# A threshold search in ten rounds of seven candidates instead of fifteen of three, with the counting shared by two engines

## What was changed

The search goes by digits of three bits: ten rounds, with seven candidates each. Of these, candidates 1 to 4 are counted by VectorE (`is_ge`, a sum), and 5 to 7 by ScalarE: it takes the sign of (candidate - gate) for each of the 256 gates and sums the signs. A second TensorE product, with a matrix of -0.5, adds them onto a start value of 128 per partition (`GATES // 2` spread over the sum), so that a gate above counts 1, one below 0, and one that is equal a half. VectorE prepares the next round's 64 combinations (8 digits by 8 candidates) while it waits; two operations on 64 elements then give all eight candidates of the next round. One last compare with an exact count closes the search. ScalarE makes one piece of the first expert's high weights in each of the first eight rounds.

The modulated rows are no longer turned back by TensorE and copied by ScalarE: GpSimd multiplies the normalised rows by the scale and adds the shift, in place, 128x2048 elements at a time, as soon as TensorE has read a batch. GpSimd also makes the low parts of the first expert's weights, which were VectorE's.

```diff
-ROUNDS = 5
-BITS = 30
+RADIX, ROUNDS = 8, 10
+GATES = TOKENS * E // P
+EXACT = 4
+SIGNED = RADIX - 1 - EXACT
...
+        next_cand, reached = (region(KK0 + 2560 + RADIX * RADIX * i, RADIX * RADIX).rearrange("p (d o) -> p d o", o=RADIX)
+                              for i in range(2))
...
# GpSimd
+            def h2_rows(b):
+
+                rows = tile_view[:, :, b, 2 * D:3 * D]
+                pool.wait_ge(norm2_ready, 2 * b + 2)
+                pool.wait_ge(h2T_psum, 4 * b + 4)
+                chain.link(nc.gpsimd.tensor_tensor(rows, rows, mod_d[:, b, 2:3, :].to_broadcast(ALL), ALU.mult))
+                nc.gpsimd.tensor_tensor(rows, rows, mod_d[:, b, 1:2, :].to_broadcast(ALL), ALU.add).then_inc(h2_ready, 1)
+
+            pool.wait_ge(mod_d_in, 16 * B)
+            for b in range(B):
+                h2_rows(b)
+            weights_low(0, range(PIECES))
...
# ScalarE
-            def h2_rows(b):
-                for m in range(4):
-                    act.wait_ge(h2_psum, 4 * b + m + 1)
-                    copy(tile_view[:, 2 * m:2 * m + 2, b, 2 * D:3 * D],
-                         ps[:, 6 + m % 2].rearrange("p (t d) -> p t d", t=2)).then_inc(h2_ready, 1)
...
-            for b in range(B):
-                h2_rows(b)
             act.wait_ge(w_in[0], 48)
             act.wait_ge(x2_ready, B)
-            weights_high(0, 0, range(PIECES))
+            nc.scalar.activation(half_ones, group_ones[:], ACT.Copy, scale=-0.5)
+            act.wait_ge(gateT_psum, 1)
+            for n in range(ROUNDS):
+                act.wait_ge(cand_ready, n + 1)
+                for i in range(SIGNED):
+                    d = EXACT + 1 + i
+                    with nc.allow_low_precision(reason="whole numbers up to 256"):
+                        last = nc.scalar.activation(ps[:, 5 + i, 0:256], ps[:, 0, 0:256], ACT.Sign, scale=-1.0,
+                                                    bias=cand[:, d:d + 1].bitcast(F32), accum_out=signs[:, i + 1:i + 2])
+                last.then_inc(signs_ready, 1)
+                if n < PIECES:
+                    weights_high(0, 0, (n,))
...
# VectorE
-            with chain.loop(BITS // 2 // ROUNDS, 4 * ROUNDS) as turn:
-                for i in range(ROUNDS):
-                    n = turn * ROUNDS + i
-
-                    link(tt(cand[:], base[:], accepted[:].to_broadcast([P, 3]), ALU.bitwise_or))
-                    for d in range(3):
-                        last = nc.vector.tensor_scalar(junk[d], gate_l, cand[:, d:d + 1].bitcast(F32), None, ALU.is_ge, ALU.add,
-                                                       accum_out=count[:, d:d + 1])
-                    last.then_inc(count_ready, 1)
-                    link(tt(theta[:], theta[:], accepted[:], ALU.bitwise_or))
-                    tt(base[:], theta[:].to_broadcast([P, 3]), digit_int[:, bass.ds(n * 3 + 3, 3)], ALU.bitwise_or)
-                    dve.wait_ge(count_psum, n + 1)
-
-                    link(nc.vector.scalar_tensor_tensor(reached[:], ps[:, 1, 0:3], float(CAP), cand[:].bitcast(F32),
-                                                        ALU.is_ge, ALU.mult))
-                    link(nc.vector.tensor_reduce(accepted[:].bitcast(F32), reached[:], AX.X, ALU.max))
...
+            for n in range(ROUNDS):
+                for d in range(1, EXACT + 1):
+                    last = nc.vector.tensor_scalar(junk[d - 1], gate_l, cand[:, d:d + 1].bitcast(F32), None, ALU.is_ge, ALU.add,
+                                                   accum_out=count[:, d:d + 1])
+                last.then_inc(count_ready, 1)
+                link(tt(next_cand.bitcast(I32), cand[:].unsqueeze(1).to_broadcast(SQUARE),
+                        digit_int[:, RADIX * (n + 1):RADIX * (n + 2)].unsqueeze(2).to_broadcast(SQUARE), ALU.bitwise_or))
+                dve.wait_ge(count_psum, n + 1)
+
+                link(nc.vector.scalar_tensor_tensor(reached, ps[:, 1, 0:RADIX].unsqueeze(1).to_broadcast(SQUARE), float(CAP),
+                                                    next_cand, ALU.is_ge, ALU.mult))
+                nc.vector.tensor_reduce(cand[:].bitcast(F32), reached, AX.X, ALU.max).then_inc(cand_ready, 1)
+                dve.wait_ge(cand_ready, n + 2)
+
+
+            link(tt(cand[:, 1:2], cand[:, 0:1], digit_int[:, RADIX * (ROUNDS - 1) + 1:RADIX * (ROUNDS - 1) + 2], ALU.add))
+            nc.vector.tensor_scalar(junk[0], gate_l, cand[:, 1:2].bitcast(F32), None, ALU.is_ge, ALU.add,
+                                    accum_out=count[:, 1:2]).then_inc(count_ready, 1)
+            dve.wait_ge(count_psum, ROUNDS + 1)
+            link(nc.vector.scalar_tensor_tensor(reached[:, 0, 0:1], ps[:, 1, 1:2], float(CAP), cand[:, 1:2].bitcast(F32),
+                                                ALU.is_ge, ALU.mult))
+            link(tt(theta[:].bitcast(F32), reached[:, 0, 0:1], cand[:, 0:1].bitcast(F32), ALU.max))
...
             mark_codes(code_0, 0, 0, BLOCKS)
             for c in range(4):
                 mark_lanes(0, c)
-            weights_low(range(PIECES // 2))
             dve.wait_ge(code_psum, 1)
             row_numbers(ps[:, 4, 2 * P:2 * P + BLOCKS], 0, BLOCKS)
             mark_codes(code_of[0], 0, BLOCKS, LISTS)
             for c in range(4):
                 mark_lanes(1, c)
-            weights_low(range(PIECES // 2, PIECES))
...
# TensorE
-            rows_back(0)
             pe.wait_ge(ones_ready, 1)
-            for i in range(BITS // 2):
-                pe.wait_ge(count_ready, i + 1)
-                mm(ps[:, 1, 0:4], group_ones_r, count[:], start=True, stop=True).then_inc(count_psum, 1)
-                rows_back(i + 1)
...
+            for n in range(ROUNDS):
+                pe.wait_ge(count_ready, n + 1)
+                mm(ps[:, 1, 0:RADIX], group_ones_r, count[:], start=True, stop=False)
+                pe.wait_ge(signs_ready, n + 1)
+                mm(ps[:, 1, EXACT:RADIX], half_ones, signs[:], start=False, stop=True).then_inc(count_psum, 1)
```

More of the change, by code:

```diff
@@ L92, in constants @@
         "group_before": (same & (p[:, None] < p[None, :])).astype(np.float32),
-        "digit_int": np.tile(np.append(4 ** np.arange(BITS // 2 - 1, -1, -1)[:, None] * np.arange(1, 4), [0, 0, 0]).astype(np.int32), (P, 1)),
+        "digit_int": np.tile(np.append(RADIX ** np.arange(ROUNDS - 1, -1, -1)[:, None] * np.arange(RADIX), [0] * RADIX).astype(np.int32), (P, 1)),
         "expert_id": np.tile(np.arange(E, dtype=np.float32), (P, 1)),
@@ L207, in adaln_block @@
         ones_l = region(T0 + 1536, 256)
-        junk = [region(T0 + start, 256) for start in (1792, 3072, 3328)]
+        junk = [region(T0 + start, 256) for start in (1024, 1792, 3072, 3328)]
         picked = region(T0 + 2048, 256).rearrange("p (t e) -> p t e", t=TILES)
@@ L255, in adaln_block @@
         sD_sb = sb("sD_sb", [HEADS, 1])
-        digit_int = sb("digit_int_sb", [P, 3 * BITS // 2 + 3], I32)
-        reached = sb("reached", [P, 3])
+        digit_int = sb("digit_int_sb", [P, RADIX * (ROUNDS + 1)], I32)
+        half_ones = arena_r[:, KK0 + 3840:KK0 + 3968]
+        next_cand, reached = (region(KK0 + 2560 + RADIX * RADIX * i, RADIX * RADIX).rearrange("p (d o) -> p d o", o=RADIX)
+                              for i in range(2))
         expert_id = sb("expert_id_sb", [P, E])
@@ L260, in adaln_block @@
         theta = sb("theta", [P, 1], I32)
[L261 to L264, removed]
+        cand = sb("cand", [P, RADIX], I32)
+        count = sb("count", [P, RADIX], F32R)
+        signs = sb("signs", [P, SIGNED + 1], F32R)
         need = sb("need", [P, 1])
@@ L305, in adaln_block @@
         bo_ready, x_ready = sem("bo_ready"), sem("x_ready")
-        shift_ready, norm2_ready, h2_psum, h2_ready, h2T_psum, h2T_ready, logit_psum, logit_ready = (
-            sem(n) for n in ("shift_ready", "norm2_ready", "h2_psum", "h2_ready", "h2T_psum", "h2T_ready",
+        shift_ready, norm2_ready, h2_ready, h2T_psum, h2T_ready, logit_psum, logit_ready = (
+            sem(n) for n in ("shift_ready", "norm2_ready", "h2_ready", "h2T_psum", "h2T_ready",
                              "logit_psum", "logit_ready"))
         ones_ready = sem("ones_ready")
+        cand_ready, signs_ready = sem("cand_ready"), sem("signs_ready")
         centred, exp_done, gate_ready, gateT_psum, count_ready, count_psum, slots_ready, slotT_psum = (
@@ L537, in _ @@
                 sp.wait_ge(gate_ready, b + 1)
-                sp.wait_ge(h2_ready, 4 * b + 4)
+                sp.wait_ge(h2_ready, b + 1)
                 sp.dma_start(row_tiles[b, :, :, D:ROW], tile_view[:, :, b, 2 * D:WIDE]).then_inc(rows_out, 16)
@@ L777, in _ @@
                 exponentials(b)
-            for b in range(B):
-                h2_rows(b)
             act.wait_ge(w_in[0], 48)
             act.wait_ge(x2_ready, B)
-            weights_high(0, 0, range(PIECES))
+            nc.scalar.activation(half_ones, group_ones[:], ACT.Copy, scale=-0.5)
[10 more added lines that the diff above has]
+                    weights_high(0, 0, (n,))
```

(58 more changed lines are left out.)

## The computation

```python
h = _layernorm(x, axis=-1) * (1 + cb) + sb
...
probs = jax.nn.softmax(xf.astype(jnp.float32) @ Wr, axis=-1)
topk_probs, topk_experts = jax.lax.top_k(probs, TOP_K)
cap = max(math.ceil(t * TOP_K * CAP_FACTOR / N_EXPERTS), 1)
for e in range(N_EXPERTS):
    mask = topk_experts == e
    gate = jnp.sum(jnp.where(mask, topk_probs, 0.0), axis=-1)
    has = jnp.any(mask, axis=-1)
    g_masked = jnp.where(has, gate, -jnp.inf)
    vals, idx = jax.lax.top_k(g_masked, cap)
    g = jnp.where(jnp.isfinite(vals), vals, 0.0)
    xe = xf[idx]
    h = jax.nn.relu(xe @ W1[e]) @ W2[e]
    y = y.at[idx].add(g[:, None] * h)
```

## Where the time went without the edit

| | |
|---|---|
| time, median of 3 runs | 1197.06 us (1194.82 to 1197.78) |
| the profiled execution | span 1195.6 us; the profile gives no other time of it |
| GpSimd, 128x512 subtractions of the convolution stage (line 582) | 128 of them, 1479 ns mean |
| busy shares | PE 94%, DVE 69%, POOL 45%, ACT 35% |
| 630 to 640 us | PE 6.03 of 10 us, DVE 7.28, ACT 2.01, POOL 0; granted clock 0.50 |
| 640 to 660 us | PE 10.18 of 20 us, DVE 16.45, ACT 4.18, POOL 0; granted clock 0.50 |
| 660 to 680 us | PE 11.57 of 20 us, DVE 16.66, ACT 4.92, POOL 0; granted clock 0.50 |
| 680 to 700 us | PE 6.18 of 20 us, DVE 17.07, ACT 4.86, POOL 0.81; granted clock 0.59 |

### Profiler output for the unedited kernel

How to read it: one execution, slowest core, us unless ns; L and a number is a source line. 1 busy time by engine, 2 the same in 40 slices (tenths; PEclk the granted TensorE clock), 3 DMA queues, 4 the chain that set the end, 5 groups by cost and what they waited for, 6 DMA issues and landing times.

```text
span 1195.6 us, 17036 instructions
## 1 busy us (share of the span) xinstructions
PE 1119.0 (94%) x5796; PEld 968.9 (81%) x5796; DVE 819.0 (69%) x1535; ACT 421.2 (35%) x765; POOL 543.6 (45%) x403
## 2 busy tenths in 40 slices
PE   8999999999999999999985549999999999999996
PEld 6877888888888888887874338889898989899896
DVE  5578999589999999998577785444454445444543
ACT  5321132233333233331572302534343444444332
POOL 3201000477777777772000042666565656575722
PEclk9999999999999999999885559999999999999999
DMA  7110012442110011102441322744535354534322
GB/s 269 36 36 12 19 47 45 145 138 69 33 33 30 26 32 33 33 22 71 141 147 37 109 80 28 217 121 84 124 82 130 90 129 97 117 58 81 63 35 27
DMA packets 73841, 93.34 MB, mean 78 GB/s; under 512 B 5780, under 2 KB 61844, under 8 KB 73800
## 3 DMA queue, kind: packets, MB, share of 16 engines
q1 hardware_dynamic: 55784, 60.95, 16.5%
q0 software_dynamic: 18016, 31.86, 13.8%
HBM read 65.28 MB, written 23.31 MB: 74 GB/s over the span
## 4 chain that ended last, share of the span: by engine, by line
PE 74%; issue 12%; DVE 7%; ACT 2%; DMA 2%; POOL 2%; SPq 0%; DVEq 0%; POOLq 0%; ACTq 0%
PE ps L1482 28%; PE ps L1630 18%; PE ps L1646 12%; PE ps L1647 6%; PE ps L1393 3%; PE ps L1510 2%; DVE arena L1178 1%; PE ps L1612 1%; DVE arena_rounded L830 1%; DMA qkv<-in_w 1%; POOL hT_low L568 1%; PE ps L1533 1%; ACT qkv L736 1%; DMA arena<-in_w_qkv 1%; PE ps L1358 1%
## 5 line engine op out<-in xcount | busy, mean ns | idle before, releaser
L1630 PE MATMUL ps<-arena_rounded,w_high 128*128 128x384 f32 (+1 forms) x768 | 210.6, 355 | 2.1 <-DVE arena_rounded L830 2.1
L582 POOL TENSOR_TENSOR kv_low<-arena,kv_high 128x512 fp32r<-128x512 f32 x128 | 185.6, 1479 | 41.1 <-ACT kv_high L634 41.1
L1482 PE MATMUL ps<-kv_high,toep_high 128*128 128x512 f32 (+1 forms) x512 | 193.1, 377 | 1.0 <-POOL kv_low L582 1.0
L1482 PE MATMUL ps<-kv_low,toep_high 128*128 128x512 f32 (+1 forms) x512 | 193.1, 377 | 0.0
L1482 PE MATMUL ps<-kv_high,toep_low 128*128 128x512 f32 (+1 forms) x512 | 192.4, 376 | 0.0
L1296 DVE SCALAR_TENSOR_TENSOR hidden_low<-ps,hidden_high 128x384 fp32r<-128x384 f32 (+1 forms) x192 | 115.6, 602 | 99.2 <-ACT hidden_high L799 98.9
L606 POOL DMA_INDIRECT out<-arena x80 | 126.2, 1578 | 105.3 <-DVE arena L830 98.1
L595 POOL DMA_INDIRECT qkv<-row_scratch,arena x80 | 82.7, 1034 | 176.4 <-DVE arena L1250 150.4
L1630 PEld LDWEIGHTS ps<-arena_rounded,w_high 128*128 128x128 f32 x768 | 140.1, 189 | 13.2 <-issue 2.5
L799 ACT ACTIVATE hidden_high<-ps 128x384 fp32r<-128x384 f32 (+1 forms) x192 | 101.3, 528 | 125.9 <-PE ps L1630 125.9
L830 DVE TENSOR_TENSOR arena<-qkv 128x512 f32 (+1 forms) x128 | 133.3, 1099 | 5.7 <-DMA qkv<-arena 5.5
(11 more groups left out here) (201 smaller groups left out, 1947.7 us busy)
## 6 DMA issues: line engine op xcount, KB each, us to landing
arena<-ssm_scratch SPq DMA_DIRECT2D x32, 320.0 KB, 3.3
qkv<-in_w SPq DMA_DIRECT2D x16, 512.0 KB, 5.1
qkv<-in_w SPq DMA_DIRECT2D x8, 1024.0 KB, 8.8
arena<-in_u SPq DMA_DIRECT2D x7, 1024.0 KB, 6.2
row_scratch<-qkv SPq DMA_DIRECT2D x4, 1056.0 KB, 4.6
qkv<-arena SPq DMA_DIRECT2D x32, 128.0 KB, 2.4
row_scratch<-arena SPq DMA_DIRECT2D x4, 1024.0 KB, 6.4
out<-qkv SPq DMA_DIRECT2D x4, 1024.0 KB, 9.2
```

Of the source, the lines that this page charges most:

```text
L582: nc.gpsimd.tensor_tensor(kv_parts[s][1][:, quarter], kv_flat[s][:, quarter], kv_parts[s][0][:, quarter].bitcast(F32), ALU.subtract).then_ ...
L1482: last = mm(ps[:, 4 * s + g, (lo - 2 * g) * B * 64:BANK], toep_parts[s][a][:, o * P:(o + 1) * P], kv_parts[s][x][:, src], start=n == 0 and ...
L1630: last = mm(ps[:, f % 4, 0:width], w1_parts[q][a][:, dc * F + f * P:dc * F + (f + 1) * P], xeT_parts[x][dc][:, 0:width], start=dc == 0 and ...
```

## Forecast, written ahead of the run

VectorE was taken to bound the kernel where the change acts. Saving 5.5 us in the search and 0.9 behind it, less 1.5 for GpSimd's interference, gave 4.9 us less: 1192.2 us, range 1188.0 to 1197.0.

## On the chip

Change in run time: +0.39%.

The changed kernel took 1202.09 us (median of 7 runs, 1200.43 to 1203.65) against 1197.06 us before: a ratio of 1.0039, 95% interval 1.0027 to 1.0050. It is slower by 5.0 us, where 4.9 us less had been forecast.

A forecast was written before the change was run, and what follows sets the result against it.

The forecast's parts named there:

- The search: Search rounds: ten at 2.9 us and an exact one of 1.5 make 30.5 us instead of 36.0, saving 5.5.
- Behind the search: After the search: VectorE loses 2.49 us of low weight parts, of which about 0.9 us had delayed the row numbers.
- the price of GpSimd's work for the routing: Token routing: GpSimd's eight operations of nearly 6 us slow VectorE's operations on two SBUF operands, costing 1.5 us.
- The rival that came near the number: Search and routing: signs of 0.75 us, search 36.5, routing slowed by 3 us, about 1200 us; slower overall had 0.09.
- the second engine, its hand-overs and the wider rounds eat the search's gain: Search: the experiments' counter-theory that the new search or its hand-overs cost, time staying near 1202 us; no chance given.

## Afterwards

### Why the prediction was wrong

Forecast were 1192.2 us, and it took 1202.1. The main cause: the modulation of the rows was put on GpSimd as eight operations of 2048 elements per partition, 4.5 us each, and while one ran, the next VectorE operation with two operands in SBUF didn't end before it. The routing of the tokens is a chain of such short operations, and it ended about 11 us later; the faster search gave 4.9 us back. With GpSimd's operations cut to 8 elements, and all else of the change left, the kernel took 1190.8 us instead of 1202.1.

- **The search** was foreseen at 30.5 us and took 31.1, with 2.95 us a round against 2.9. This step was right. ScalarE's signs ended 0.2 us ahead of VectorE's counts, so moving three of seven candidates to ScalarE cost no wait. With the new search alone, rows and low weight parts as before, the kernel took 1190.4 us against 1197.2, a gain of 6.8 us (interval 4.8 to 8.7), where the search's own is 4.9. In the profiles the routing, the same code, ran 1.9 us faster there, at a granted clock of 0.83 instead of 0.66 from 585 to 595 us. The clock of that stretch is known for one execution of each kernel only, so whether it explains the medians too is not shown.
- **Behind the search** 0.9 us was foreseen from the low weight parts that left VectorE, and 0.6 us came (35.17 us instead of 35.75; with the parts still on VectorE and only the search new, 35.68).
- **The step that failed is the price of GpSimd's work for the routing**: "The routing's are short (64 elements), and the large ones have slack; I take 1.5 us." It was 11.2 us by the two profiles, and 12.1 by the times when the rows alone were moved to GpSimd in the old kernel (1209.3 us). I had read a mean, 1.10 us for a 128x512 VectorE operation where such operations follow each other every 0.62 us undisturbed, as a slower rate, and scaled it down with the number of elements. It was a mixture: some operations ran at full speed, others stood still until GpSimd's operation of 1.3 to 1.6 us had ended. In the trace of before one of them began at 367.65 us, while GpSimd worked from 367.26 to 368.88, and ended at 369.42, after 1.77 us. The cost of a hold doesn't scale with the VectorE operation but with the GpSimd one, and that grew from 512 to 2048 elements (to 4.5 us, where nearly 6 had been forecast).
- **The rival that came near the number did so by luck.** It gave about 1200 us, by signs of 0.75 us each, a search of 36.5 us and a routing slowed by 3 us. The signs took 0.45, the search 31.1, and the routing lost 11.2.

The trace of before had shown it, in the view that gives the shortest, the median and the longest of a group instead of its mean (ns):

```profile
L830 DVE TENSOR_TENSOR arena<-qkv x128: 675/686/1785, 217.5 to 542.4; 128x512 f32 x120, 128x512 f32<-128x512 f32 x8
```

A median of 686 ns beside a mean of 1099 and a longest of 1785 is not an engine at 60% of its rate; it is one that sometimes waits.

How the holds make 11 us: three of the long ones (4.12, 4.45 and 4.54 us instead of about 0.23) lie behind the last residual addition, 12.4 us more than undisturbed. There VectorE had once waited 3.95 us for ScalarE's exponentials, and that wait vanished into the first hold; a hold of 0.85 us adds 0.7. The stretch from that addition to the first compare grew by 9.2 us (27.5 to 36.7). The stretch ahead of it holds the other two. That of 4.22 us had 2.0 us of slack to swallow part of it, and the stretch grew by 2.0 (36.3 to 38.3). That of 4.02 us, in the routing of the first batch, cost nothing: VectorE waits for TensorE's products behind it (7.92 us before, 4.95 after), and the third batch's residual addition came no later behind the second's (18.98 us, 18.93 before; at the higher granted clock 17.31 us with the rows alone moved to GpSimd, 17.32 with GpSimd's operations cut to 8 elements).

The hold works per instruction. With the same elements in pieces of 256 (0.69 us each) the kernel took 1197.4 us: a held operation lasted about one piece, but there were more of them. So short pieces soften it and don't cure it; VectorE's chain of dependent short operations meets a GpSimd operation nearly each time. By the Trainium skill (SBUF — State Buffer, Who interferes with whom), VectorE's second SBUF port pair is shared with GpSimd and taken for a whole instruction, and whoever comes second "fully blocks"; it names VectorE operations with two SBUF inputs among those that take it. This case's trace agrees, by ends that lie 0.02 to 0.1 us apart, and in both directions: a GpSimd operation that began 0.03 us behind a VectorE operation of 2.29 us took 6.64 us instead of 4.5. That it is these ports which are taken no run here can show.

The rival, that the second engine, its hand-overs and the wider rounds eat the search's gain, is refuted: with the new search alone the kernel took 1190.4 us, 0.9944 of the time before.

### What to carry to other kernels

Before work goes to GpSimd "for nothing", look at what VectorE does meanwhile: if that is a chain of short operations with two SBUF operands on the critical path, each can last until the GpSimd operation beside it ends, and the price is set by GpSimd's instruction, not by VectorE's. Put such work where VectorE reads PSUM, reduces or waits, and cut it short where it can't be moved. And when a group's mean lies well above its time alone, look at shortest, median and longest before scaling it.

### What the runs showed of the hardware that was not expected

- While GpSimd ran a 4.5 us operation, VectorE's batch-norm statistics, reciprocals and reductions, and its copies from PSUM, kept their times (a reciprocal took its 0.21 us within such an operation); of what fell beside one, only operations with two SBUF operands were held. With the short pieces a cast and an operation with one tensor operand, SBUF to SBUF, were held too (0.75 and 0.61 us instead of 0.20).
- Between the two GpSimd operations of a batch a waiting VectorE operation got its turn each of the three times that one waited (before the GpSimd starts at 585.90, 624.09 and 635.99 us in the changed kernel), so a run of long GpSimd operations holds VectorE once per operation, not once for the whole run.
- From 585 to 595 us the granted clock was 0.66 in two profiles and 0.83 in four others, of kernels that share the code of that stretch but for GpSimd's part; the routing took 1.9 us longer at the lower clock with the rows on TensorE and ScalarE (63.8 against 61.9), and 1.4 us with them on GpSimd (75.0 against 73.7). A difference of that size between two single profiles needn't be the change's.
- ScalarE's sign with a sum over 256 columns followed the one before it after 0.45 us; the read-out of 0.19 to 0.21 us overlapped the next.
